# A decoder layer on one core: k projected once with a swap by transfers, layer norm on ScalarE, a later power at chunk ends

## What was changed

For the cross blocks k is projected once. ScalarE adds the bias and writes it out of PSUM, two transfers within SBUF copy each half of the partitions to the other half's place, and GpSimd does the two products with cosine and sine and the sum; the steps of the later k tasks move. In the attention blocks VectorE now computes z with the opposite sign; ScalarE subtracts (`mean - z'`) and scales by the reciprocal deviation, in four activations a block, where VectorE had two instructions. At the ends of expert chunks GpSimd's power, VectorE's last norm and the store come three units later.

```diff
-LAST = MOE0 + NC * NE - EARLY + 14
+LAST = MOE0 + NC * NE - EARLY + 18
...
-CROSS_AT = {"k": -47, "k_hi": -45, "k_mid": -43, "k_stack": -37, "q": -34, "q_hi": -33, "q_mid": -32, "q_stack": -32, "v": -29,
+CROSS_AT = {"k": -47, "k_rope": -41, "k_hi": -39, "k_mid": -37, "k_stack": -34, "q": -34, "q_hi": -33, "q_mid": -32, "q_stack": -32, "v": -29,
...
+                    if name == "k":
+                        sp.wait_ge(roped[1], j - B + 1)
+                        if j > B:
+                            sp.wait_ge(full_ready[1], turn_of(1, j - 1) + 1)
+                        for half in range(2):
+                            sp.dma_start(rope[1][P // 2 * (1 - half):P // 2 * (2 - half), 1, :],
+                                         rope[1][P // 2 * half:P // 2 * (half + 1), 0, :]).then_inc(k_swapped, 16)
...
-                        if unit == NE * (c + 1) + DOWN_LAG + 5:
+                        if unit == NE * (c + 1) + DOWN_LAG + 8:
                             sp.wait_ge(y3_ready, c + 1)
...
-                        pairs = [(w_cross[:, WK, :], ctxT), (w_cross[:, WKS, :], ctxT)]
+                        pairs = [(w_cross[:, WK, :], ctxT)]
...
-                if name == "k":
-                    rope_side(1, j)
...
                 if name == "proj":
                     dve.wait_ge(e_filled, e_turn(name, j) + 1)
+                    if j:
+                        dve.wait_ge(y_ready, j)
...
-                    ins = dve.tensor_tensor(z[:, :, :].rearrange("p n d -> p (n d)"), ps_e[:, 0:NT * D],
-                                            res[:, b * NT:(b + 1) * NT, :].rearrange("p n d -> p (n d)"), ALU.add)
+                    ins = dve.scalar_tensor_tensor(z[:, :, :].rearrange("p n d -> p (n d)"), ps_e[:, 0:NT * D], -1.0,
+                                                   res[:, b * NT:(b + 1) * NT, :].rearrange("p n d -> p (n d)"),
+                                                   ALU.mult, ALU.subtract)
...
-                if name == "ln":
-                    dve.wait_ge(rstd_ready, j + 1)
-                    y = y1 if is_local(j) else y2
-                    for k in range(NT):
-                        last = dve.tensor_scalar(y[:, b * NT + k, :], z[:, k, :], mean_var[:, k, 0:1],
-                                                 rstd[:, k:k + 1], ALU.subtract, ALU.mult)
-                    last.then_inc(y_ready, 1)
-                    dve.wait_ge(y_ready, j + 1)
...
-                    if m == NE * (c + 1) + DOWN_LAG + 2:
+                    if m == NE * (c + 1) + DOWN_LAG + 5:
                         last_norm(c)
...
+                if name == "k":
+                    act.wait_ge(a_filled, a_turn("k", j) + 1)
+                    if j > B:
+                        act.wait_ge(full_ready[1], turn_of(1, j - 1) + 1)
+                    act.activation(rope[1][:, 0, :], ps_a[:, 0:S], ACT.Identity,
+                                   bias=bias[:, XK:XK + 1]).then_inc(roped[1], 1)
...
+                if name == "ln":
+
+                    act.wait_ge(var_ready, j + 1)
+                    y = y1 if is_local(j) else y2
+                    for k in range(NT):
+                        ins = act.activation(y[:, b * NT + k, :], z[:, k, :], ACT.Identity, scale=-1.0,
+                                             bias=mean_var[:, k, 0:1])
+                    ins.then_inc(centred, 1)
+                    act.wait_ge(centred, j + 1)
+                    act.wait_ge(rstd_ready, j + 1)
+                    for k in range(NT):
+                        ins = act.activation(y[:, b * NT + k, :], y[:, b * NT + k, :], ACT.Copy,
+                                             scale=rstd[:, k:k + 1])
+                    ins.then_inc(y_ready, 1)
...
-                if name == "k":
+                if name == "k_rope":
+                    pool.wait_ge(roped[1], j - B + 1)
+                    pool.wait_ge(k_swapped, 32 * (j - B + 1))
+                    if j == B:
+                        pool.wait_ge(ld_cross, 64)
+                    for i, table in enumerate((cos_t, sin_t)):
+                        ins = pool.tensor_tensor(rope[1][:, i, :], rope[1][:, i, :], table[:, :], ALU.mult)
+                    ins.then_inc(k_turned, 1)
+                    pool.wait_ge(k_turned, j - B + 1)
                     sum_rope(1, j)
...
-                    if unit_at(n) == NE * (c + 1) + DOWN_LAG + 1:
+                    if unit_at(n) == NE * (c + 1) + DOWN_LAG + 4:
                         pool.wait_ge(var3_ready, c + 1)
```

More of the change, by code:

```diff
@@ L277, in decoder_layer @@
         half_stacked = [sem("q_half_stacked"), sem("k_half_stacked")]
+        k_swapped, k_turned = sem("k_swapped"), sem("k_turned")
+        centred = sem("centred")
         v_ready = sem("v_ready")
@@ L830, in rope_side @@
             def rope_side(side, j):
[L831 to L835, removed]
+                b0 = XQ
+                dve.wait_ge(a_filled, a_turn("q", j) + 1)
                 if j > B:
```

## What the kernel has to compute

```python
x = _layernorm(x + attn(x))                 # |i - j| <= 64
x = _layernorm(x + xattn(x, ctx))           # below
x = _layernorm(x + ffn(x))                  # 16 experts, top 2, and 2 shared

def rotate_half(x):
    x1, x2 = jnp.split(x, 2, axis=-1)
    return jnp.concatenate([-x2, x1], axis=-1)
q = proj(query, Wq, bq)
k = proj(key, Wk, bk)
v = proj(value, Wv, bv)
q = q * cos + rotate_half(q) * sin
k = k * cos + rotate_half(k) * sin

def _layernorm(x, axis=-1, eps=1e-05):
    m = jnp.mean(x, axis=axis, keepdims=True)
    v = jnp.var(x, axis=axis, keepdims=True)
    return (x - m) / jnp.sqrt(v + eps)
```

## Where the time went without the edit

| what | value |
|---|---|
| median of 3 runs | 264.34 us (261.85 to 266.06) |
| the profiled execution's own time | 263.76 us |
| its span | 262.0 us |
| TensorE busy | 234.3 us, 89% |
| VectorE busy | 205.4 us, 78% |
| ScalarE busy | 150.1 us, 57% |
| GpSimd busy | 132.7 us, 51% |
| chain that ended last | TensorE 56%, VectorE 19%, DMA 7%, GpSimd 5%, ScalarE 3% |

### One profiled run, no edit

How to read it: one execution, slowest core, us unless ns; L and a number is a source line. 1 busy time by engine, 2 the same in 40 slices (tenths; PEclk the granted TensorE clock), 3 DMA queues, 4 the chain that set the end, 5 groups by cost and what they waited for, 6 DMA issues and landing times.

```text
span 262.0 us, 6038 instructions
## 1 busy us (share of the span) xinstructions
PE 234.3 (89%) x2015; PEld 177.2 (68%) x2015; DVE 205.4 (78%) x533; ACT 150.1 (57%) x358; POOL 132.7 (51%) x220
## 2 busy tenths in 40 slices
PE   3797798999997998988998999999999999999991
PEld 1443555776674575754565557788879999899990
DVE  5868655678678688897799887886769979999982
ACT  2311165665674475765667557777575588477660
POOL 4518045345545465475648104354334756597791
PEclk9999799999999899997999799999999999999997
DMA  6377286350446443455250074422213333349600
GB/s 200 103 205 190 69 220 205 85 135 4 114 129 265 90 137 112 111 154 140 75 167 8 6 134 73 88 64 81 70 40 74 98 113 66 85 106 150 124 12 20
DMA packets 23607, 28.33 MB, mean 108 GB/s; under 512 B 2728, under 2 KB 20328, under 8 KB 22728
## 3 DMA queue, kind: packets, MB, share of 16 engines
q1 hardware_dynamic: 21784, 26.57, 39.9%
q10 hardware_dynamic: 1792, 1.38, 1.9%
HBM read 24.01 MB, written 3.74 MB: 106 GB/s over the span
## 4 chain that ended last, share of the span: by engine, by line
PE 56%; DVE 19%; DMA 7%; issue 7%; POOL 5%; ACT 3%; SPq 1%; POOLq 0%; ACTq 0%; DVEq 0%
PE ps_o L576 10%; PE ps_s L713 9%; PE ps_s L535 8%; DVE row_max L826 7%; PE ps_t L556 6%; PE ps_a L638 4%; POOL h_full L1267 4%; PE ps_s L529 3%; PE ps_a L742 3%; PE ps_e L661 3%; DMA q_stack<-scratch_parts 3%; DVE k_stack L957 2%; PE ps_t L713 2%; DMA scratch_parts<-probs 2%; PE ps_o L742 2%
## 5 line engine op out<-in xcount | busy, mean ns | idle before, releaser
L826 DVE TENSOR_REDUCE row_max<-ps_s 128x2 f32<-128x384 f32 (+1 forms) x128 | 75.8, 620 | 21.8 <-PE ps_s L535 18.9
L1014 ACT ACTIVATE probs<-ps_t 128x384 f32<-128x384 f32 (+1 forms) x128 | 67.6, 543 | 36.6 <-PE ps_t L556 36.1
L535 PE MATMUL ps_s<-k_stack,q_stack 72*128 72x192 bf16 (+1 forms) x256 | 47.1, 266 | 4.7 <-DVE row_max L826 3.8
L556 PE MATMUL ps_t<-q_stack,k_stack 75*128 75x192 bf16 (+1 forms) x256 | 46.4, 262 | 0.0
L1267 POOL TENSOR_TENSOR h_full<-q_stack,k_stack 128x256 f32<-128x256 f32 x35 | 29.6, 861 | 18.0 <-DVE q_stack L950 12.1
L535 PEld LDWEIGHTS ps_s<-k_stack,q_stack 72*128 72x128 bf16 x256 | 22.3, 100 | 21.6 <-DVE row_max L826 7.6
L576 PE MATMUL ps_o<-probs,v_ones 128*32 128x192 f32 (+1 forms) x512 | 32.4, 373 | 1.1 <-ACT probs L1014 1.1
L1256 POOL TENSOR_SCALAR_AFFINE_SELECT probs<-probs 128x128 f32<-128x128 f32 (+1 forms) x64 | 20.2, 350 | 25.8 <-ACT probs L1014 25.8
L1267 POOL TENSOR_TENSOR h_full<-q_stack 128x256 f32<-128x256 f32 x29 | 24.0, 838 | 17.5 <-DVE q_stack L950 9.1
L713 PE MATMUL ps_s<-y2T_hi,w_gu_hi 128*128 128x256 f32 x94 | 29.0, 309 | 1.1 <-issue 0.6
L556 PEld LDWEIGHTS ps_t<-q_stack,k_stack 75*128 75x128 bf16 x256 | 24.3, 99 | 6.6
(11 more groups left out here) (164 smaller groups left out, 517.0 us busy)
## 6 DMA issues: line engine op xcount, KB each, us to landing
k_stack<-scratch_w SPq DMA_DIRECT2D x35, 128.0 KB, 3.1
k_stack<-scratch_parts SPq DMA_DIRECT2D x21, 192.0 KB
q_stack<-scratch_w SPq DMA_DIRECT2D x29, 128.0 KB, 2.9
q_stack<-scratch_parts SPq DMA_DIRECT2D x8, 288.0 KB
w_gu<-w_gu_dram SPq DMA_DIRECT2D x9, 256.0 KB, 5.5
q_stack<-scratch_parts SPq DMA_DIRECT2D x3, 576.0 KB
scratch_parts<-k_parts SPq DMA_DIRECT2D x21, 64.0 KB
scratch_parts<-q_parts SPq DMA_DIRECT2D x6, 192.0 KB, 2.5
```

The source lines that it names most:

```text
L535: last = pe.matmul(dst[:, k * width:(k + 1) * width], q_stack[j % NS][0:KS_ROWS, h, qt * P:(qt + 1) * P], k_stack[j % NS][0:KS_ROWS, h, k0 ...
L556: last = pe.matmul(dst[:, kt * width:(kt + 1) * width], k_stack[j % NS][0:KT_ROWS, h, kt * P:(kt + 1) * P], q_stack[j % NS][0:KT_ROWS, h, ...
L826: dve.tensor_reduce(row_max[j % 2][:, qt, 2 * pair:2 * pair + 2], ps_s[unit % 2][:, 0:2 * width].rearrange("p (k w) -> p k w", k=2), AX.X, ...
L1014: act.activation(probs[:, unit % PT_RING, 0:width], ps_t[unit % 2][:, 0:width], ACT.Exp, scale=SCALE).then_inc(exp_done, 1)
```

## On the chip

The kernel now needs 8.8% more time.

The changed kernel takes 285.84 us (median of 4 runs, 284.67 to 286.81) against 263.1 us of the kernel before on the same chip. The ratio is 1.088, with a 95% interval of 1.078 to 1.098: slower by about 23 us. Medians here are over all executions of a kernel and ratios over its fast ones alone (within 1.5% of the fastest), so a ratio need not be the quotient of the two medians beside it.

The account below looks back on a forecast made before the run. It took attention as bound by TensorE and VectorE holding each other through two score buffers, and the experts by nearly always busy TensorE. Sum: 264.3 - 2.1 - 2.0 + 1.0 - 0.7 = 260.5 us, range 256.5 to 266.

Parts of the forecast that it names:

- the layer norm's move to ScalarE: Attention blocks: 32 small activations, 9 us in all, mostly fit ScalarE's gaps; standing before exponentials and waiting for GpSimd's power charged 1 us.
- the k chain: Cross blocks: k's transfers and three GpSimd products start at the same step, with slack before the stack is read; charged nothing.
- the strongest way to a slower kernel: Attention blocks: ScalarE delays exponentials about 1.2 us in each of eight, VectorE's relief not coming back; about 271 us.
- The size of one activation: New layer-norm activations on ScalarE: estimated 0.28 us each, from a 128x256 one of 0.38 us.
- VectorE's relief: Attention part: VectorE loses rope (3.8 us) and layer-norm instructions (6.6 us); about 2 us of these 10 credited.
- TensorE's 2.1 us: Cross k projections: half of 4.2 us goes, about 2.1 us, all lying in order with the scores.
- The later power at the ends of the expert chunks: Expert chunk ends, TensorE idle 0.56 us of 7 and 0.71 us of 8: moving the power gives back about 0.7 us.

## Afterwards

### Why the prediction was wrong

I predicted 260.5 us, with a range to 266; 285.84 us was measured. The work that the change takes from TensorE and VectorE did go; the price of where the new work was put was misread. About 13 us of the loss come from the late landing of two transfers that swap the halves of k, and the rest, about 10 us, from the layer norm's move to ScalarE.

**Main cause: the k chain was charged nothing.** The step that failed said that the new chain of k (copy by ScalarE, two transfers, three GpSimd instructions) "still has slack before the stack is read", and put its cost at nothing. I looked only at the last reader. The two transfers sit in an issuing queue that walks its steps in order, directly behind the preceding block's q, which must be written, land and be read back first: in one block the copy was ready at 76.5 us and the transfers were issued at 80.8 us and landed at about 85.4 us. In the chain of work that ended last these transfers hold 5% of the span, about 14 us. GpSimd stood before the rotation for up to 7.0 us in a block, ScalarE behind GpSimd for up to 5.3 us, and the exponentials behind ScalarE. With the k part undone the kernel took 273.24 us; with only the two transfers and the wait for them left out 272.87 us; with projection, copy and transfers seven steps earlier 273.63 us; and the changed kernel 285.84 us. So the late landing costs some 12 to 13 us beside the layer norm's part (15.0 us without it, 277.38 against 262.4 us), and the work that came with it none that can be measured. Placing the rotation four steps later instead did not help (283.11 us): the stop moved to the q stacks, for which TensorE then waited 10.9 us.

The Trainium skill, in "DMA: Bandwidth & Descriptors", section "Rules for kernel authors", advises to issue a transfer early and wait for its semaphore late so that the fixed cost overlaps. This case agrees in part: issuing earlier brought 285.84 down to 273.63 us, and waiting later alone brought it only to 283.11 us.

**Second cause: the layer norm's move to ScalarE was charged 1 us and cost about 10 us.** The charge was for four activations per block that stand ahead of the exponentials and wait for VectorE's statistics and GpSimd's power. That they might hold the exponentials stood in the prediction, as the strongest way to a slower kernel, priced at about 1.2 us in each of eight blocks; I discounted it because ScalarE waits 36.1 us for score products in all. That total is spread over 47 waits of at most 2.9 us; with two score buffers, as I read it, a gap elsewhere does not pay for a hold here, which no run shows by itself. With the k part undone, so with the layer norm on ScalarE and the later power left, the kernel was slower than the kernel before by 10.8 us (273.24 against 262.4 us). With the layer norm put back on VectorE and the transfers kept it took 277.38 us, 8.5 us less than the changed kernel.

How the move costs that much is only in part shown. At one block the pause between two exponentials was 1.12 us before, 2.44 us with the activations alone and 3.57 us with their waits. But over all eight norms ScalarE waited only 1.8 us, at the first two. When the four activations no longer waited for statistics and power, 268.35 us were measured against 265.12 us of the kernel before on the same chip, a ratio of 1.019 whose interval (0.996 to 1.041) doesn't settle how the cost divides between the wait and the four activations. And 3.0 of the 10.1 us by which the first expert product came later with the k part undone were lost before any layer norm ran, 2.0 of them before the first block; whether that belongs to the change, one execution cannot tell.

The size of one activation was off too: I estimated 0.28 us from a 128x256 one of 0.38 us, and a 128x128 one took 0.39 us. The row it came from was of another kind: it copies from PSUM with no per-partition operand, and the new ones read a mean or a reciprocal deviation per partition. A 128x256 one with a per-partition bias took 0.47 us in the kernel before:

```profile
L1083 ACT ACTIVATE oT_n<-ps_e,bias 128x256 f32<-128x256 f32 x8 | 3.8, 473 | 0.9 <-PE ps_e L666 0.9
```

The Trainium skill, in "ScalarE: Activation LUTs", section "Rules for kernel authors", sends adds and multiplies to VectorE rather than ScalarE. The rows agree for the sum: VectorE did centring and scaling of a tile in one instruction of 0.41 us, ScalarE needs two of 0.39 us; a single instruction is no slower on ScalarE here.

**VectorE's relief, credited 2 us, and TensorE's 2.1 us, are not seen in the time.** Two us were credited of some 10 us of work that leaves VectorE, and 2.1 us for half of the k projections. The relief is real, 205.4 to 198.1 us busy, and the k projection fell from 4.2 to 2.5 us. But VectorE's wait for scores rose from 18.9 to 43.9 us: while TensorE stands for exponentials, VectorE gets no scores to take maxima of. The kernel without the transfers, which has the k part's saving on both engines, stands at 272.87 us beside 273.24 us of the one with two projections, a difference within the spread of the runs.

**The later power at the ends of the expert chunks, credited 0.7 us, gave nothing.** From the first expert product to the end it is 107.8 us before and 107.9 us after.

**TensorE's clock fell along with the stops, which no term held.** Of its two levels, 1.00 is 2.4 GHz, and a mean below it holds time at the other, 1.2 GHz. The mean granted clock fell from 0.967 to 0.914, and in the attention stretch from 0.95 to 0.85, while TensorE's busy time rose from 234.3 to 244.1 us with fewer instructions; ahead of its falls TensorE had stood for up to 3.4 us at a time for exponentials. I take that part to be inside the two causes, which no run shows apart from them: without the transfers it was 0.942, with the k part undone 0.947, with the layer norm back on VectorE 0.946.

### What to carry to other kernels

Work that moves to another engine takes that engine's place in line, so price it there: what stands behind it in that engine's program, and when does its input arrive? Busy shares and total waits don't answer that; the timeline around the one step does. For a transfer, look at what its queue must issue and wait for ahead of it, not only at when its result is needed; if it is late, issue it earlier rather than place the reader later.

### What the runs showed of the hardware

A copy of 64 KB within SBUF took 3.5 to 6.2 us from issue to landing (3.9 us in the median) when it went out right behind the reads of a q stack (576 KB in all), and 1.9 to 5.0 us (2.3 us in the median) when it went out seven steps earlier. Issuing one of them held the queue for 0.53 to 1.05 us. An activation of 128x128 fp32 with a per-partition operand took 0.39 us within SBUF. From PSUM to SBUF a 128x256 one took 0.38 us without such an operand and 0.47 us with one.
